# Two stages reordered: y's scaling and the B and C products moved ahead in the state space, the norm's product ahead of the second rounding in FP4

### What is the reference?

```python
h = _layernorm(x) * (1 + ca) + sa                    # layer 1, first half
q = apply_rope((h @ W_in.T)[:, :, 0])                # state space; q is the residual too
z, xBC, dt = split(rmsnorm(q, norm_pre_w) @ W_zxbcdt.T)
x_ssm, Bm, Cm = split(silu(causal_conv4(xBC) + conv_b))
y = ssd(x_ssm, softplus(dt + dt_bias), A, Bm, Cm) + D_param * x_ssm
x = x + ga * (rmsnorm(y * silu(z), norm_gated_w) @ W_out.T + q)
h = _layernorm(x) * (1 + cb) + sb                    # second half: FP4
def fp4_linear(x, w):                                # blocks of 16: max |x| / 6 is the scale,
    return fp4_quant_dequant(x) @ fp4_quant_dequant(w).T   # values go to the grid 0 .. 6
x = x + gb * fp4_linear(silu(fp4_linear(h, w_gate)) * fp4_linear(h, w_up), w_down)
```

### What does the change do?

State space, TensorE: the B and C products are issued ahead of the output projection of the group before, and wait for what that projection waited for (the copy of the transposed y out of the shared banks). ScalarE: the square for the second norm is issued between B's tap and C's tap, no longer ahead of both. VectorE: y's scaling is issued ahead of the layer norm's product, and the residual addition (`end`) between B's and C's convolutions, no longer ahead of both. FP4, VectorE: the layer norm's product (`divide`) is issued ahead of the hidden part's second rounding; ScalarE: the shift that follows it is issued ahead of the two gates.

```diff
--- before.py
+++ after.py
@@ -1549,10 +1549,12 @@
                 if more:
                     project(n)
                 if not first:
-                    output(i - 1)
+                    pe.wait_ge(yT_done, i)
                 for c, ps in enumerate((ps_b, ps_c)):
                     nc.tensor.matmul(two(ps[:]), k.wxbc[:, DIN + c * P:DIN + (c + 1) * P], hpad[:, :, DCONV - 1:],
                                      start=True, stop=True).then_inc(bc_ready, 1)
+                if not first:
+                    output(i - 1)
                 if more:
                     norm_var_pe(nc, k, pe, rms, n + 1, ps_col)
                 between(i, 0)
@@ -1649,10 +1651,9 @@
                     norm_shift_act(nc, k, act, ln, n + 1, n, hT, 1, 0, h_ready)
                 if not first:
                     turn(i - 1)
-                if more:
-                    norm_square_act(nc, act, rms, n + 1, q[:], q_ready)
-
                 for c, (ps, out) in enumerate(((ps_b, bT), (ps_c, cT))):
+                    if c == 1 and more:
+                        norm_square_act(nc, act, rms, n + 1, q[:], q_ready)
                     act.wait_ge(bc_ready, 2 * i + (c + 1))
                     nc.scalar.activation(out[:], ps[:], ACT.Identity, scale=k.convw_bc[:, c, DCONV - 1:],
                                          bias=k.convb_bc[:, c:c + 1]).then_inc(tap_done, 1)
@@ -1788,15 +1789,15 @@
                     nc.vector.tensor_tensor(xs[:, 2 * b:2 * b + 2, :], ps_x[b][:].rearrange("p (t f) -> p t f", f=DIN),
                                             bc(k.convb_x[:].unsqueeze(1), [P, 2, DIN]), ALU.add).then_inc(xb_done, 1)
                     if b == 0:
+                        if not first:
+                            normalise_y(i - 1)
                         if more:
                             norm_divide_dve(nc, dve, ln, n + 1, ps_spread[:])
-                        if not first:
-                            normalise_y(i - 1)
                 if more:
                     rotate(n)
-                if not first:
-                    end(i - 1)
                 for c, (ps, out) in enumerate(((ps_b, bT), (ps_c, cT))):
+                    if c == 1 and not first:
+                        end(i - 1)
                     dve.wait_ge(tap_done, 2 * i + (c + 1))
                     for j in range(DCONV - 1):
                         lag = DCONV - 1 - j
@@ -2082,11 +2083,11 @@
                 size_h(i, 1)
                 if left == 2:
                     touch()
+                if left == 2:
+                    shift(i + 2)
                 if left:
                     gate(i + 1, 0)
                     gate(i + 1, 1)
-                if left == 2:
-                    shift(i + 2)
                 turn_hidden(i, 0)
 
             bodies(act, first_input, body, lambda i: turn_hidden(i, 1))
@@ -2164,9 +2165,9 @@
                 hidden_scale(i, 1)
                 if left == 2:
                     inverse(i + 2)
-                hidden_round(i, 1)
                 if left == 2:
                     divide(i + 2)
+                hidden_round(i, 1)
                 if not first:
                     residual(i - 1)
                 ch.close()
```

### What did one profiled run look like?

One profiled execution on the slowest core, in us unless ns is written; L12 is line 12 of the kernel. 1 busy time (PEld: TensorE's weight loads), 2 busy tenths in 40 slices (PEclk: granted clock), 3 DMA queues, 4 the chain that ended last, 5 costly groups with the idle time before them and its releaser, 6 DMA issues. The chain is left out here.

```text
span 2190.3 us, 43092 instructions
## 1 busy us (share of the span) xinstructions
PE 1900.2 (87%) x13297; PEld 1335.7 (61%) x13297; DVE 1664.8 (76%) x3502; ACT 1267.4 (58%) x2398; POOL 806.0 (37%) x716
## 2 busy tenths in 40 slices
PE   3774999999859999999999997989998998587886
PEld 2442666666547777777777775666666665354543
DVE  5664888888758777877877865788788787388886
ACT  1442666666666676677667643555555555366663
POOL 0332444344435545555555551221221121055453
PEclk9997999999969999999999998999999999699998
DMA  6565322222100000000000000000000000000000
GB/s 220 159 177 145 88 86 83 84 83 85 49 1 1 1 1 0 0 0 0 0 0 0 0 1 1 0 0 0 0 0 0 0 0 0 1 10 17 17 14 20
DMA packets 108130, 73.50 MB, mean 34 GB/s; under 512 B 13432, under 2 KB 104784, under 8 KB 107440
## 3 DMA queue, kind: packets, MB, share of 16 engines
q1 hardware_dynamic: 104344, 66.63, 10.5%
q10 hardware_dynamic: 3736, 6.25, 0.8%
HBM read 45.57 MB, written 27.26 MB: 33 GB/s over the span
## 5 line engine op out<-in xcount | busy, mean ns | idle before, releaser
L1171 POOL TENSOR_TENSOR b_hidlow<-b_hid,b_hidhigh 128x512 fp32r<-128x512 f32 x272 | 350.9, 1290 | 335.7 <-ACT b_hidhigh L1214 335.7
L898 ACT ACTIVATE a_prob<-a_t 128x512 f32<-128x512 f32 x384 | 208.4, 595 | 117.5 <-PE a_t L780 117.5
L1234 ACT ACTIVATE b_act_g<-b_g 128x512 f32<-128x512 f32 x272 | 162.3, 597 | 167.3 <-PE b_c L1127 164.4
L937 DVE TENSOR_REDUCE a_negmax<-a_s 128x4 f32<-128x1024 f32 (+1 forms) x192 | 231.7, 1219 | 23.9 <-PE a_s L759 23.9
L1345 DVE TENSOR_TENSOR b_gu<-b_act_g,b_u 128x512 f32<-128x512 f32 x256 | 174.6, 682 | 91.5 <-ACT b_act_g L1234 91.5
L713 POOL TENSOR_SCALAR_AFFINE_SELECT a_prob<-a_prob 128x512 f32<-128x512 f32 (+1 forms) x192 | 150.3, 813 | 247.0 <-DVE a_mparts L945 244.2
L1214 ACT CAST b_hidhigh<-b_hid 128x512 fp32r<-128x512 f32 x272 | 167.7, 616 | 45.0 <-DVE b_hid L1354 44.0
L1354 DVE TENSOR_TENSOR b_hid<-b_gu,b_c 128x512 f32<-128x512 f32 x256 | 174.3, 681 | 4.2
L1703 POOL TENSOR_TENSOR c_adtu<-upto,c_adt 128x512 f32<-128x512 f32 x64 | 64.7, 1042 | 259.3 <-DVE c_adt L1782 259.3
L1138 PE MATMUL b_out<-b_hidhigh,b_wdhigh 128*128 128x512 f32 x272 | 154.1, 567 | 1.4 <-POOL b_hidlow L1171 1.4
L1538 PE MATMUL c_p<-wconv,c_hpad 128*128 128x256 f32 x512 | 121.8, 387 | 0.0
(11 more groups left out here) (340 smaller groups left out, 4925.2 us busy)
## 6 DMA issues: line engine op xcount, KB each, us to landing
parts_q<-a_partq SPq DMA_DIRECT2D x128, 128.0 KB, 2.3
a_qst<-parts_q SPq DMA_DIRECT2D x128, 128.0 KB
a_kst<-parts_k SPq DMA_DIRECT2D x256, 48.0 KB
parts_k<-a_partk SPq DMA_DIRECT2D x48, 128.0 KB, 2.4
a_kst<-parts_k SPq DMA_DIRECT2D x128, 32.0 KB
out<-xT SPq DMA_DIRECT2D x16, 256.0 KB, 2.0
xT<-in_xT ACTq DMA_DIRECT2D x1, 2048.0 KB, 13.3
xT<-in_xT SPq DMA_DIRECT2D x1, 2048.0 KB, 15.8
```

Source lines behind the costliest of these rows:

```text
L898: nc.scalar.activation(out, src, ACT.Exp, scale=float(HD) ** -0.5).then_inc(exp_done, 1)
L937: nc.vector.tensor_reduce(out, src, X, ALU.max, negate=True).then_inc(max_done, 1)
L1171: nc.gpsimd.tensor_tensor(hidp[1][:, slot, :], hid[:, (p + s) % 2, :], hidp[0][:, slot, :].bitcast(F32), ALU.subtract).then_inc(hlow_done, 1)
L1234: nc.scalar.activation(act_g[:, (p + s) % 2, :], ps_g[(p + s) % 2][:], ACT.Silu).then_inc(silu_done, 1)
```

### How long did it take before?

| | |
|---|---|
| time, median of 3 | 2188.93 us (2188.47 to 2189.26) |
| the profiled execution: its time / its span | 2192.35 us / 2190.3 us |
| busy: TensorE, its weight loads | 87%, 61% |
| busy: VectorE, ScalarE, GpSimd | 76%, 58%, 37% |
| mean granted TensorE clock | 0.957 of full |

### What was predicted before the run?

The prediction took the vector engine as nearly always busy in both stages, its short waits being what reordering can win. State space 2 us and FP4 5 us off 2188.9 gave about 2182 us, range 2168 to 2193.

### What happened to the run time?

New time over old: 1.002, so close to no change.

| | before | after |
|---|---|---|
| time, median of 10 | 2189.38 us (2186.46 to 2192.68) | 2194.70 us (2191.83 to 2196.47) |
| ratio, 95% interval | | 1.002 (1.0012 to 1.0028) |
| span of the profiled execution | 2190.3 us | 2193.1 us |

A forecast was written before the change was run, and what follows sets the result against it.

The forecast's parts named there:

- The forecast's two terms: State space: 0.1 us times 15 repetitions, about 2 us won; FP4: 0.35 us times 13 repetitions, about 5 us won.
- The product waits about as long for its spread instead, so nothing is won at that place.: FP4, before the second rounding: the moved norm product's spread wait replaces the 0.76 us wait for ScalarE's magnitude; no gain.
- The gate product starts earlier: I take 0.35 us.: FP4: h shifted and turned before the gates shortens VectorE's 0.82 us gate wait by an estimated 0.35 us per repetition.
- Such work collides: State space: y's scaling waits for one or two 1.0 us GpSimd instructions of adtu, leaving 0.1 us per repetition.
- the 0.6 us: State space: gain per repetition if nothing interfered, from filling VectorE's waits of 1.47 us (spread) and 0.56 us (B's tap).
- The strongest way to the other side: State space: scaling and GpSimd alternate, norm's product 1 us late with q, 0.8 us net cost in 15 repetitions; 2196 us.

### Why the kernel became slower, and which steps of the prediction failed

The kernel went from 2189.38 to 2194.70 us, ratio 1.002 (1.0012 to 1.0028); 2182 was forecast, with 2168 to 2193 as the range, so the direction and the range both failed. (The forecast's two terms, 1.5 and 4.6 us, were rounded up to 2 and 5.)

The main cause of the loss is in FP4: the change moved one small instruction of VectorE, the scale of the next input, from just behind a multiplication of GpSimd into it. With FP4's part of the change alone the kernel took 2193.18 us beside 2189.54 (ratio 1.0014, 1.0005 to 1.0023); with GpSimd's multiplication held until the scale was made it took 2190.69, so 2.5 of the 3.6 us went (95% interval 0.8 to 4.2 us, by resampling the runs of the two). The scale takes about 0.8 us in place of 0.18 in every repetition of the loop. At full clock that is a repetition of 16.80 us in place of 16.17, and 16.27 with the hold. With the state space part alone the kernel took 2190.33 beside 2190.8 (1.0004, 0.9995 to 1.0014): no loss seen, and no gain either, where 2 us were forecast.

In the traces the loss stands mostly in the first turn of FP4's code, before the residual additions begin. From the second product of the stage to the first residual addition the FP4 code of before took 33.6 to 33.7 us in four traces, the changed one 35.6 us alone and 37.3 in the changed kernel. There the scale met the whole multiplication and took 1.37 us, and the layer norm's product waited 3.11 us for its spread (the reciprocal deviation, which TensorE spreads over the partitions) and held the rounding behind it. The collision is the larger part: with the multiplication held the wait was still 2.94 us, and the turn 34.5. The other 1.7 us of the changed kernel's trace stand where TensorE was granted half its clock for 3.4 us of this turn; in the trace of FP4's part alone that stretch isn't there. The next twelve repetitions took 202.6 us in the changed kernel and 204.5 with FP4's part alone, against 202.7 to 203.5 with the code of before.

**"The product waits about as long for its spread instead, so nothing is won at that place."** The spread wait is 1.23 us at full clock, against 0.76 us for the magnitude; VectorE comes out of the pair 0.2 us later (3.18 us from the inverse to the residual addition, 2.96 before). Close in the loop, wrong in its first turn: there the rounding no longer filled the wait.

**"The gate product starts earlier: I take 0.35 us."** This is the step that failed in FP4, in two ways. The wait of 0.82 us that it was to shorten was read in a repetition at the lower clock. It stood in the 8 of 12 repetitions with a mean clock of 0.90, and in none of the 4 at 1.00. At the lower clock it did shrink, to 0.19 to 0.30 us in the changed kernel, but the repetitions stayed about as long (17.1 to 17.25 us, against 16.9 to 17.7 in four traces with the code of before). At full clock there was nothing to win. The second way is the collision, for which the prediction had no term. The reduction for the next input started 0.23 us sooner behind the residual addition, since h was already turned, and that put the scale instruction, over 32 elements and 0.18 us long, under GpSimd's multiplication, where it cost 0.64 us. So the repetition lost 0.63 us at full clock where 0.35 was to be won: -0.23 + 0.64 + 0.22. The prediction reckoned with GpSimd in one stage and not in the other. The twelve repetitions together hardly lost, because in the changed kernel's trace more of them had the full clock (9 of 12, and 4 before).

**"Such work collides: the scaling waits for one or two GpSimd instructions, and that returns most of the 0.6 us: 0.1 us is left."** That the two collide was right. The scaling grew from 1.85 to 2.97 us, and the layer norm's product came 9.03 us behind `expo`, an instruction of VectorE that marks the start of a repetition, where it had come 6.88 us behind it. Both sizes were too small, and that their difference came out near the forecast is luck. With the whole state space part and GpSimd's adtu (four instructions of 1.04 us) held until y was scaled, the repetition was 31.46 us against 32.96 in the kernel before: 1.50 us were there to be won and not 0.6, and the kernel took 2165.95 us beside 2190.8 (0.9893, 0.9878 to 0.9909). The collision took back 1.63 of them and not 0.5 (33.09 in the changed kernel, 0.13 longer than before and not 0.1 shorter). About 0.7 us of the 1.50 may be the hold's own, an estimate, since the scaling was 0.71 us longer than undisturbed in the kernel before too (1.85 and 1.14). What the 0.6 left out is TensorE: it turns the scaled y ahead of the projection of h, it waited 1.03 us for that scaling in the kernel before, and VectorE waited 2.30 us for the projection. With y's scaling put back alone the repetition was 32.71 us (the kernel 2186.97 us beside 2190.8), so the earlier B and C products and what was moved with them won 0.25 us; C's convolution started 0.68 us sooner, but the scan behind it then waited for TensorE and ScalarE.

The traces show which instructions collide. The scaling of y and xdt, the product of x and dt (1199 ns or 2746), all of whose tensors lie in SBUF, stretch beside GpSimd, while the layer norm's product, with one input in PSUM, took 0.69 us in the middle of adtu (at 1508.42 in the kernel before, adtu from 1506.11 for 4.03 us). The Trainium skill, "SBUF — State Buffer", section "Who interferes with whom", states this rule: "Issue order, not op shape, decides who blocks", the later one waits for the whole instruction of the other, and VectorE instructions with at most one input in SBUF, outside the two-port modes, are free of it. Of y's scaling and of FP4's scale, which are tensor_scalar instructions with one SBUF tensor as input, the same section of the Trainium skill says that their kind can enter these modes. The traces agree, with the numbers above, as far as these instructions did wait; in which mode they ran no run here shows.

**"The strongest way to the other side: the scaling and GpSimd take turns."** That happened: three of the four scaling instructions ended 0.1 to 0.2 us behind one of GpSimd's (they took 0.61, 1.12 and 1.13 us, the fourth 0.34), and the product came 2.15 us later, not 1. But q came only 0.37 us later and the repetition grew by 0.13 us, not 0.8. That this rival's 2196 us lies near the measured 2194.70 is luck: it named no way for FP4, where the loss came from.

What stays open: the two stages' losses by medians add up to about 3.2 us (3.64 and -0.47) where the whole change measured 5.3; the intervals allow both. The split between first turn and loop is read from one trace of each kernel. No run holds adtu with the order of before, so the share of the hold alone in the 1.07% isn't shown. And nothing here shows why the same FP4 code is granted the full clock in 9 of 12 repetitions of one execution and in 4 of 12 of another; with ScalarE's shift put back behind the gates it was 8 of 12.

### What carries over to other kernels?

When VectorE work is moved into a gap, look at what GpSimd does in that gap as well: here an instruction over 32 elements in SBUF waited there for a whole GpSimd instruction (1.37 us in place of 0.18), while one that read PSUM went through in its usual 0.69 us. Look further at who else waits for the moved work: here TensorE did, and q began 1.24 us sooner once y was scaled early and undisturbed. A collision can be taken away by making the engine with slack wait: here GpSimd had stood idle for 15.5 us before adtu, and one more wait on it turned a change worth nothing in that stage into 1.07%. Before a wait is counted as time to win in every repetition, look at several repetitions: the 0.82 us at the gate stood only in those at the lower clock. And before a product is put ahead of other work to fill a wait, ask what it waits for itself: an instruction in order holds all that stands behind it.

### What was new of the hardware?

- An instruction of 32 elements of VectorE took 1.37, 0.82 or 0.18 us, by where it fell in a GpSimd instruction of 1.39 us; four instructions over 256 elements each took 1.14 us together without GpSimd, and 2.97 beside it.
- Of xdt on VectorE and skip on GpSimd, which meet in every repetition, the one that comes first keeps the other waiting: they took 2.77 and 2.35 us with GpSimd 0.66 us ahead, and 1.20 and 3.39 us with both starting within 0.02 us.
- In FP4 the granted clock is not a property of the order alone: identical code had a mean of 1.00 in 4 or in 9 of 12 repetitions.
